# A graph-attention layer with experts: the node stage's loads, norms and constant adds put at other places

**Profile.** One profiled execution on the slowest core, in us unless ns is written; L12 is line 12 of the kernel. 1 busy time (PEld: TensorE's weight loads), 2 busy tenths in 40 slices (PEclk: granted clock), 3 DMA queues, 4 the chain that ended last, 5 costly groups with the idle time before them and its releaser, 6 DMA issues. The chain is left out here.

```text
span 1248.0 us, 18090 instructions
## 1 busy us (share of the span) xinstructions
PE 993.0 (80%) x4932; PEld 803.7 (64%) x4933; DVE 754.5 (60%) x1974; ACT 551.0 (44%) x1338; POOL 654.8 (52%) x621
## 2 busy tenths in 40 slices
PE   4946778878787887868707999998549999999873
PEld 3725566656566665656505777777429999999763
DVE  7455888888787888878879545747761111111127
ACT  1477666657566566664003233431114333333313
POOL 4177777777777777777028430100344555555205
PEclk9966887878787788878757999997559999999987
DMA  5655545555555555454083100000486666676363
GB/s 171 210 191 146 177 147 179 147 177 150 175 176 149 164 160 180 146 179 111 3 248 124 49 0 0 21 22 22 147 264 184 209 204 211 202 204 202 106 210 103
DMA packets 94133, 183.16 MB, mean 147 GB/s; under 512 B 13083, under 2 KB 56426, under 8 KB 90730
## 3 DMA queue, kind: packets, MB, share of 16 engines
q1 hardware_dynamic: 66426, 105.70, 26.0%
q0 software_dynamic: 26624, 75.80, 21.3%
q10 hardware_dynamic: 1008, 0.79, 0.3%
HBM read 160.35 MB, written 21.89 MB: 146 GB/s over the span
## 5 line engine op out<-in xcount | busy, mean ns | idle before, releaser
L554 POOL DMA_INDIRECT arena<-xs_t,src_at x416 | 400.5, 963 | 153.1 <-issue 117.0
L794 PE MATMUL bank<-arena 128*128 128x273 f32 x832 | 300.5, 515 | 28.0 <-issue 26.4
L794 PEld LDWEIGHTS bank<-arena 128*128 128x128 f32 x832 | 195.5, 249 | 80.2 <-issue 30.6
L593 DVE TENSOR_TENSOR arena<-arena,bank 128x273 f32 x416 | 181.4, 436 | 70.7 <-PE bank L794 49.1
L707 ACT ACTIVATE arena<-lane,neglocal 128x128 f32<-128x128 f32 x416 | 131.8, 387 | 109.8 <-PE bank L794 109.7
L1569 DVE COPY arena<-bank 128x256 f32<-128x256 f32 x64 | 27.2, 424 | 218.6 <-DVEq L75 218.6
L1684 PE MATMUL bank<-arena 128*128 128x128 f32 x1024 | 126.6, 277 | 0.0
L1434 POOL DMA_INDIRECT y_t<-arena,row_out x64 | 63.1, 986 | 112.9 <-POOLq L75 103.1
L1684 PEld LDWEIGHTS bank<-arena 128*128 128x128 f32 x1024 | 121.3, 194 | 0.1
L1700 PE MATMUL bank<-arena 128*128 x512 | 121.2, 379 | 0.0
L678 DVE TENSOR_TENSOR arena<-arena,bank 128x1024 f32<-128x1024 f32 x104 | 120.0, 1217 | 0.9
(11 more groups left out here) (286 smaller groups left out, 1336.5 us busy)
## 6 DMA issues: line engine op xcount, KB each, us to landing
arena<-in_ew SPq DMA_DIRECT2D x80, 512.0 KB, 8.5
arena<-slots_t SPq DMA_DIRECT2D x26, 1024.0 KB, 5.5
arena<-xs_t,src_at POOLq DMA_INDIRECT x416, 2.9
arena<-y_t SPq DMA_DIRECT2D x6, 640.0 KB, 9.4
xs_t<-arena SPq DMA_DIRECT2D x5, 680.0 KB, 3.6
arena<-xs_t SPq DMA_DIRECT2D x5, 680.0 KB, 6.9
arena<-in_x SPq DMA_DIRECT2D x5, 640.0 KB, 7.5
xln_t<-arena SPq DMA_DIRECT2D x5, 640.0 KB, 5.2
```

The costliest lines, as they stand in the source:

```text
L554: g.indirect_dma_start(out=xg[:, n % RING, s, 0:ROW], out_offset=None, in_=scratch["xs"], in_offset=bass.IndirectOffsetOnAxis(ap=src_at[:, ...
L593: v.tensor_tensor(sums, sums, banks[2 + j % SUM_BANKS][:, 0:SUMS].unsqueeze(1), ALU.add).then_inc(s_add, 1)
L794: pe.matmul(banks[2 + j % SUM_BANKS][:, 0:SUMS], hot[:, n % HOTS, s, :], xg[:, n % RING, s, :], start=True, stop=True).then_inc(s_sum, 1)
```

**Timings so far.**

| what | before |
|---|---|
| median of 3 runs | 1245.69 us (1245.62 to 1248.46) |
| profiled execution, time | 1249.79 us |
| its span | 1248.0 us |
| TensorE busy | 993.0 us (80%) |
| VectorE busy | 754.5 us (60%) |
| GpSimd busy | 654.8 us (52%) |
| ScalarE busy | 551.0 us (44%) |

**Task.**

```python
x = x + gat(layernorm(x), edges)        # below
x = x + moe(layernorm(x))               # below

# gat: per edge a score, softmax over the edges of a node (and its own row), weighted sum
h  = layernorm(out + bias + xln) * ln1_g + ln1_b
ff = gelu(h @ ffn_W1.T + ffn_b1) @ ffn_W2.T + ffn_b2
return layernorm(h + ff) * ln2_g + ln2_b

# moe: two experts by the gate's logits
logits = x @ gate_w + gate_b
y = x + sum_k(weight_k * expert_k(x))
return layernorm(y) * gamma + beta
```

**Patch.** In the node stage, the feed-forward weights, the six row vectors and the first group's own rows are loaded during the edge stage, and the normed input rows of two groups near its end; GpSimd adds the attention bias to those two groups after its last gather, and in the node stage it begins once the first group is normalised. VectorE multiplies the first group's own part. The shift of x goes by groups. Two square roots are placed behind the fourth quarter-pair of Gelus of the last up product, and the norms of the groups before the last stand ahead of the last group's residual. A gate's turn is issued ahead of the gate product before it. The beta adds move to GpSimd in the expert stage, behind its first eight gathers. Gamma is loaded with the gate's weights, and is applied block by block.

```diff
 # edge stage, SyncE
+                    if n == TURNED:
+                        sp.wait_ge(s_ready, 1)
+                        sp.dma_start(fw1, a["ffn_W1T"].rearrange("(k p) n -> p k n", p=P)).then_inc(s_fw, 16)
+                        sp.dma_start(fw2, a["ffn_W2T"].rearrange("(k p) n -> p k n", p=P)).then_inc(s_fw, 16)
+                        sp.dma_start(fb1, a["ffn_b1"]).then_inc(s_fw, 16)
+                        for i in range(6):
+                            sp.dma_start(vecs[:, i, :], a["vecs"][i:i + 1, :].to_broadcast([P, D])).then_inc(s_vec, 16)
+                        rows_in(sp, 0, own_in[0], scratch["xs"]).then_inc(s_nin[0], 16)
+                sp.wait_ge(s_sum, (LOTS - RING // 2) * LOT)
+                for g in range(EARLY_GROUPS):
+                    rows_in(sp, g, xln[:, of_group(g), :], scratch["xln"]).then_inc(s_nin[g], 16)
 # edge stage, GpSimd, after the gathers
+                g.wait_ge(s_vec, 16 * 6)
+                g.wait_ge(s_nin[0], 32)
+                g.wait_ge(s_nin[1], 16)
+                for i in range(EARLY_GROUPS):
+                    g.tensor_tensor(xln[:, of_group(i), :], xln[:, of_group(i), :], spread(vecs[:, 0, :], GROUP), ALU.add).then_inc(s_biased, 1)
 # node stage, GpSimd
                 p.wait_ge(s_self, 1)
-                own_part(0)
+                p.wait_ge(s_hs, 1)
                 for g in range(GROUPS):
                     if g + 1 < GROUPS:
                         own_part(g + 1)
                     keep(g)
                     if g == 0:
                         p.wait_ge(s_x0in, 16)
-                        p.tensor_tensor(x1, x1, spread(vecs[:, 4, :]), ALU.add).then_inc(s_shift, 1)
-                p.wait_ge(s_gw, 48)
-                for g in range(GROUPS):
-                    rows = of_group(g)
-                    p.wait_ge(s_xn, g + 1)
-                    p.tensor_tensor(x1[:, rows, :], x1[:, rows, :], spread(beta, GROUP), ALU.add).then_inc(s_x1b, 1)
+                    p.tensor_tensor(x1[:, of_group(g), :], x1[:, of_group(g), :], spread(vecs[:, 4, :], GROUP), ALU.add).then_inc(s_shift, 1)
 # node stage, ScalarE
+                        if g == GROUPS - 1 and f == 3:
+                            root(GROUPS - 2, 1, s_var2, s_std2)
+                            root(GROUPS - 3, 2, s_var3, s_std3)
 # node stage, VectorE
-                        v.wait_ge(s_vec, 16 * 6)
-                        link(v.tensor_tensor(xln[:, rows, :], xln[:, rows, :], spread(vecs[:, 0, :], GROUP), ALU.add))
-                        v.wait_ge(s_own, 1)
+                        v.wait_ge(s_biased, EARLY_GROUPS)
+                        link(v.tensor_tensor(got.rearrange("p t (h c) -> p (t h) c", c=C),
+                                             own_in[0].rearrange("p t (h c) -> p (t h) c", c=C + 2)[:, :, 0:C],
+                                             wself[:, rows, :].rearrange("p t h -> p (t h)").unsqueeze(2).to_broadcast([P, GROUP * H, C]), ALU.mult))
...
+                second_norm(GROUPS - 2)
+                third_norm(GROUPS - 3)
+                third_norm(GROUPS - 2)
+                residual(GROUPS - 1)
+                second_norm(GROUPS - 1)
+                third_norm(GROUPS - 1)
+                for c in range(GROUPS):
                     choose(c)
 # gate, TensorE
+                for g in range(GROUPS - 2):
+                    pe.wait_ge(s_gtc, 3 * (g + 1))
+                    gate_turn(g + 1)
+                    gate(g)
 # expert stage, GpSimd, behind the first eight gathers
+                for g in range(GROUPS):
+                    rows = of_group(g)
+                    link(gp.tensor_tensor(x1[:, rows, :], x1[:, rows, :], spread(beta, GROUP), ALU.add))
 # last part: SyncE, GpSimd, ScalarE
-                sp.dma_start(gamma, a["evecs"][0:1, :].to_broadcast([P, D])).then_inc(s_gamma, 16)
...
-                    if g < GROUPS - 1:
-                        gp.wait_ge(s_nr9, GROUP * (g + 1))
-                        gp.tensor_tensor(yn[:, rows, :], yn[:, rows, :], spread(gamma, GROUP), ALU.mult).then_inc(s_gain9, 1)
-                    else:
-                        for b in range(g * GROUP, (g + 1) * GROUP):
-                            gp.wait_ge(s_nr9, b + 1)
-                            gp.tensor_tensor(yn[:, b, :], yn[:, b, :], gamma, ALU.mult).then_inc(s_gain9, 1)
+                    for b in range(g * GROUP, (g + 1) * GROUP):
+                        gp.wait_ge(s_nr9, b + 1)
+                        gp.tensor_tensor(yn[:, b, :], yn[:, b, :], gamma, ALU.mult).then_inc(s_gain9, 1)
...
-                s.wait_ge(s_gamma, 32)
+                s.wait_ge(s_eps, 1)
```

More of the change, by code:

```diff
@@ L501, in build @@
         dlane = at(o, LOTS)[0:H]; o += LOTS
+        early_at = o
         tkey = at(o, LOTS, P); o += LOTS * P
@@ L505, in build, with spread, of_group, rows_in @@
         assert o <= WIDE_AT, o
+        o = early_at
+        fw1 = at(o, KD, F); o += KD * F
+        fw2 = at(o, KF, D); o += KF * D
+        vecs = at(o, 6, D); o += 6 * D
+        fb1 = at(o, KF); o += KF
+        own_in = [at(o, GROUP, ROW)]; o += GROUP * ROW
+        assert o <= ARENA, o
+        xln = at(2 * BLOCKS * D, BLOCKS, D)
+        EARLY_GROUPS = 2
+        assert (2 * BLOCKS + EARLY_GROUPS * GROUP) * D <= RING * LOT * SUMS
+        s_nin = [sem(f"node_rows_loaded{g}") for g in range(GROUPS)]
+        s_fw = sem("ffn_weights_loaded")
+        s_vec = sem("row_vectors_loaded")
+        s_biased = sem("first_group_biased")
+        def spread(vec, n=BLOCKS):
+            return vec.unsqueeze(1).to_broadcast([P, n, D])
+        def of_group(g):
+            return slice(g * GROUP, (g + 1) * GROUP)
+        def rows_in(sp, g, buf, src):
+            return sp.dma_start(buf, src.rearrange("(t p) d -> p t d", p=P)[:, of_group(g), :])
         def heads_of(r, s0, s1):
@@ L841, in build @@
         x1 = at(BLOCKS * D, BLOCKS, D)
-        xln = at(2 * BLOCKS * D, BLOCKS, D)
         o = 3 * BLOCKS * D
@@ L851, in build @@
         rden = at(o, BLOCKS, H); o += BLOCKS * H
[L852 to L855, removed]
         hs = at(o, GROUP, D); o += GROUP * D
-        assert o <= acc_at
-        o = acc_at + BLOCKS * SUMS
         fturn = at(o, KD * GROUP, P); o += KD * GT
@@ L861, in build @@
         gturn = at(o - KF * GT, 2, KD * GROUP, P)
-        h1in = at(o, 2, GROUP, ROW); o += 2 * GROUP * ROW
+        own_in.append(at(o, GROUP, ROW)); o += GROUP * ROW
+        assert o <= acc_at, o
+        o = acc_at + BLOCKS * SUMS
         logits = at(o, BLOCKS, EXPERTS); o += BLOCKS * EXPERTS
-        assert o <= ARENA
+        assert o <= early_at
         top = kind[:, 0:BLOCKS * 8].rearrange("p (b n) -> p b n", n=8)
@@ L869, in build @@
         gb = neglocal[:, KD * EXPERTS:(KD + 1) * EXPERTS]
+        gamma = neglocal[:, (KD + 1) * EXPERTS:(KD + 1) * EXPERTS + D]
         beta = src_at[:, 0:D].bitcast(fp32)
         DOWN_BANKS = 3
-        s_nin = [sem(f"node_rows_loaded{g}") for g in range(GROUPS)]
         s_x0in = sem("x_rows_loaded")
-        s_fw = sem("ffn_weights_loaded")
-        s_vec = sem("row_vectors_loaded")
         s_self = sem("self_weights_ready")
@@ L895, in build @@
         s_x1 = sem("layer_output_ready")
-        s_x1b = sem("layer_output_shifted")
         s_xn = sem("normed_output_ready")
@@ L902, in build @@
         s_xnst = sem("normed_output_stored")
[L904 to L909, removed]
         half = GT // 2
@@ L914, in _ @@
             def _(sp):
-                def rows_in(g, buf, src):
-                    return sp.dma_start(buf[:, of_group(g), :], src.rearrange("(t p) d -> p t d", p=P)[:, of_group(g), :])
-                for g in range(GROUPS):
-                    if g == 2:
-                        sp.dma_start(x1, a["x"].rearrange("(t p) d -> p t d", p=P)).then_inc(s_x0in, 16)
+                for g in range(1, GROUPS):
                     if g >= 2:
                         sp.wait_ge(s_own, g - 1)
[L923 to L928, removed]
+                    rows_in(sp, g, own_in[g % 2], scratch["xs"]).then_inc(s_nin[g], 16)
+                    if g == 1:
+                        sp.dma_start(x1, a["x"].rearrange("(t p) d -> p t d", p=P)).then_inc(s_x0in, 16)
+                    if g >= EARLY_GROUPS:
+                        rows_in(sp, g, xln[:, of_group(g), :], scratch["xln"]).then_inc(s_nin[g], 16)
                 sp.dma_start(gw, a["gate_w"].rearrange("(k p) n -> p k n", p=P)).then_inc(s_gw, 16)
@@ L931, in _ @@
                 sp.dma_start(beta, a["evecs"][1:2, :].to_broadcast([P, D])).then_inc(s_gw, 16)
+                sp.dma_start(gamma, a["evecs"][0:1, :].to_broadcast([P, D])).then_inc(s_gw, 16)
                 for g in range(GROUPS):
@@ L946, in own_part @@
                     own = h1[:, rows, :].rearrange("p t (h c) -> p (t h) c", c=C)
-                    loaded = h1in[:, g % 2, :, :].rearrange("p t (h c) -> p (t h) c", c=C + 2)[:, :, 0:C]
```

(92 more changed lines are left out.)

**Predicted.** The prediction took waits of one engine that hold up everything else as the bound. Its terms, -15 + 2.5 - 1 - 5 - 10 = -28.5, gave 1217 us; it said 1219, as hidden waits take back a little, between 1211 and 1229.

**After the run.** New time over old: 0.9725, so faster.

The changed kernel takes 1210.09 us (median of 4 runs, 1208.57 to 1218.25) against 1245.65 us (median with a fourth run); the ratio is 0.9725, 95% interval 0.9679 to 0.9772. The profiled execution takes 1209.83 us, its span is 1207.8 us. The profiled execution of the kernel before was 4.1 us above its median, so the two spans differ by 40.2 us where the medians differ by 35.6.

The account below looks back on a forecast made before the run.

Parts of the forecast that it names:

- the three places: Node stage entry, end of the node stage and final norm, where one engine waits and everything else with it.
- Entry: Start of the node stage: vector wait, part of the bias step, held-up scalings and a small step go, -15 us.
- Biases under the last lot: End of the edge stage: two biases on GpSimd hold up VectorE's two-operand steps, +2.5 us.
- Feed-forward groups: Node stage's feed-forward groups: bound by TensorE, only the first gap shrinks, -1 us.
- End of the stage: End of the node stage: norms under the up product leave TensorE's chain; two table loads cost about 2.5; net -5 us.
- Last part: Final norm: without ScalarE's 10.64 us wait for gamma, TensorE's own pace sets the end, -10 us.
- Beta adds in the expert stage: Expert stage: the beta adds move under the weight loads of the experts, 0 us.

**Why the prediction was right, and what it mis-sized.**

The direction and the three places were right; the forecast was 1219 us (1211 to 1229) and the kernel took 1210.09, just below the range. One term, the end of the node stage, was far too small.

- Main cause, as measured: three stretches in which one engine held up the rest are shorter. In the profiled executions the entry to the node stage (to TensorE's first turn) fell from 33.5 to 18.5 us, the stretch from the first gate turn to the expert stage from 40.7 to 23.5, and the last part from 63.3 to 52.9. Together that is 42.7 us. The largest part is the gate: before, most of it ran at half of TensorE's clock (a granted clock of 1.00 is 2.4 GHz, of 0.50 1.2 GHz), and with the turns put back alone the kernel is 13 us slower.
- Entry, forecast -15, measured -15.1, and part by part as summed: the wait for the six vectors (6.41 to 0.32 us), the bias step of 3.67 replaced by one of 1.49, and two VectorE steps held up beside GpSimd (6.27 to 2.07, 2.89 to 0.16). When GpSimd alone was let go earlier again, the first turn came 4.6 us later, which is what two VectorE additions lost beside GpSimd's.
- Biases under the last lot, forecast +2.5, measured +3.8 in that lot: two VectorE steps of 0.28 us took 1.29 and 2.19. The edge stage as a whole grew by 1.1 us, since earlier lots came sooner for a reason that is not known.
- Feed-forward groups, forecast -1, measured -2.1.
- End of the stage, forecast net -5, measured -17.2 + 2.3 = -15. This is the mis-sized term. The forecast said that once the norms lie under the up product, TensorE's chain of turns and gate products is left, at about 6 us a group. It kept the product at the 4.45 us of its rows, and that was its time at half the clock: in the gate of the kernel before the mean granted clock was 0.55, in the changed kernel 0.83, and a product takes 2.30 us for most of it, a group 3.3. The forecast gave no value to the new order of the turns. With the turns alone put back the stretch took 35.1 us, at a clock of 0.50 from its second product on, and the kernel 1222.9; with the same old order and idle products in its pauses of 0.5 to 0.8 us, the clock stayed at 1.00, the stretch took 23.9 us and the kernel 1209.85. So it is the clock, and not the order as such, that makes 11.2 of the 11.7 us. The rule in the Trainium skill (TensorE: Matmul & The Clock Gate, HAM oscillation — how this bites in real kernels) is that waits between bursts of matmuls can make the next burst start at the low clock. Its case is long waits for transfers, so it does not by itself reach pauses as short as these; the run with filled pauses does, with 2.40 us a product in place of 4.45.
- The forecast also gave no value to the beta adds' leaving the gate. With norms and turns both put back the stretch took 38.2 us and not 40.7.
- Moving the norms, the plain reason for a gain here, is worth little by itself: with the old order of turns it takes 38.2 to 35.1 us, and the interrupted last up product costs 2.3 of the 3.1. With the new order of turns it counts (44.6 to 23.5): with the norms late, each of those turns waits 2.5 to 3.7 us for one of them.
- Last part, forecast -10, measured -10.4, of which 8.1 came back when gamma alone was loaded late again. That TensorE's pace sets the end then held: its mixing products run without a stop. The forecast put all of it on that load; the 2.3 us left are put down to the multiply by blocks, beside which VectorE's shift step takes 0.17 us and not 2.6. So this term came out near its size partly by luck.
- Beta adds in the expert stage, forecast 0: the stretch is 292.9 us before and 292.5 to 294.1 in the kernels with them; no cost is seen.

The profiled execution of the kernel before was about 4 us slower than its median, and where in the trace those lie was not settled; so the stretches here sum to 40.2 us less where the medians differ by 35.6. The forecast's sum was 28.5, and the end of the stage alone measured 10 more than its term.

**What to carry to other kernels.**

Before a matmul's duration is used in a sum, look at the granted clock of the stretch it was read from: a chain of short products with pauses between may be running at half the clock, and closing the pauses (by order, or by idle products) can be worth more than the work taken away: here 11 us against 3 for the norms alone. Where two engines' chains are nearly as long as each other, price the changes together, because either one alone leaves the other chain standing. A wait for a small constant behind large loads, and a two-operand GpSimd step beside VectorE's critical ones, are both cheap to find in the timeline; moved, they gave back 15.1 us at the entry and 8.1 of a 10.9 us wait in the last part.

**What the runs showed of the hardware that was not expected.**

With the old order of turns the granted clock fell from 1.00 (2.4 GHz) to 0.50 (1.2 GHz) where TensorE's pauses were only 0.5 to 0.8 us long, and it stayed at 1.00 when they were filled with products whose results nobody reads; with that added work the stretch was 11.2 us shorter. The length of a pause does not decide it alone: in the changed kernel the clock stayed at 1.00 behind a first pause of 0.80 us, and fell only behind a second of 0.81, the wait for the last norm, so that the last two products took 7.36 us where two at the full clock take 4.6.
